# The last pass over the tokens moved beside the last eight expert blocks, on one Trainium2 core

### What is the reference?

```python
gate_scores = softmax(x @ Wg + bg)
topk_scores, topk_idx = top_k(gate_scores, 2)
topk_scores = topk_scores / (sum(topk_scores) + 1e-08)
...
for e in range(8):
    y = gelu(x @ W1[e] + b1[e]) @ W2[e] + b2[e]
    output = output + y * combine_w[..., e:e + 1]
...
g = silu(output)
x = x + s * g            # the kernel's output
```

### Which lines change?

The single blocks are now set between the pair blocks from block 17 on, so that the last eight blocks (31 to 38) are pairs, the "late" ones. The rows of the blocks before them go to `result1` and to a second copy, `other1`; both are filled with zeros ahead, in 16 steps (two stores of 512 KB each) during the first layer's experts. The last pass over all tokens runs beside blocks 31 to 35, on three buffers for `both` and five for `xs`. Rows of tokens in late blocks come out of that pass unfinished. Each late block finishes its own rows: it gathers the tokens' `x`, `s` and weights (`fin`) and the token's other result (`other`), combines them, and scatters the finished rows to the output after all plain stores have landed. A token with both choices in late blocks is written by both; the writes are in block order, so the later one holds. Silu is computed by tanh. Rows are gathered three blocks ahead in place of two.

```diff
+LATE, FIRST_SINGLE = 8, 17
+BLOCKS = [(2, 2 * n) for n in range(PAIR_SLOTS)]
+for n in range(SINGLE_SLOTS):
+    BLOCKS.insert(FIRST_SINGLE + 2 * n, (1, 2 * PAIR_SLOTS + n))
...
+EARLY, LAST = NSLOT - LATE, NSLOT - 1
...
+ZERO_ROWS = 4 * P
+ZERO_AT = [ex for ex in range(4, E0) if ex % GROUP != 2][:TOPK * T // ZERO_ROWS]
...
+XSR, BR = 5, 3
+XS_AT, LATE_ROWS_AT = CHUNKS + 1, CHUNKS + 2
+MIXED_AT = [[0], [1, 2], [3], [4, 5], [6, 7]]
+PUT_AT = {EARLY + 5: (0, 1), EARLY + 6: (2, 3, 4), EARLY + 7: (5, 6)}
...
     for n in range(NSLOT):
         ch = n + 1
-        if n + 2 < NSLOT:
-            add("load_rows1", n + 2)
+        if n + XR < NSLOT:
+            add("load_rows1", n + XR)
         add("w1", n)
...
-        add("w2", n)
+        if n > EARLY:
+            add("late_gate", n - 1)
+            add("late_rest", n - 1)
+        for q in MIXED_AT[n - EARLY] if EARLY <= n < EARLY + len(MIXED_AT) else ():
+            add("weigh", q)
+            add("mix", q)
+        for q in MIXED_AT[n - EARLY] if EARLY <= n < EARLY + len(MIXED_AT) else ():
+            add("gate1", q)
+            add("store", q)
+        for m in PUT_AT.get(n, ()):
+            add("late_put", EARLY + m)
+        if n >= EARLY:
+            add("late_scale", n)
+        if n < LAST:
+            add("w2", n)
+        else:
+            for j in range(2):
+                add("w2_last", j)
...
-        add("y1_out", n)
+        if n < LAST:
+            add("y1_out", n)
+        if EARLY <= n + 1 < NSLOT:
+            add("late_other", n + 1)
+        if EARLY <= n < LAST:
+            add("late_sum", n)
         if n + WR < NSLOT:
             add("load_weights", n + WR)
-        if n == XS_AT:
-            add("load_xs")
+        if XS_AT <= n < XS_AT + XSR:
+            add("load_xs", n - XS_AT)
+        if n + 1 == EARLY:
+            for q in range(BR):
+                add("load_both", q)
+        if n >= LATE_ROWS_AT:
+            for _ in range(min(SLOT_TILES[n], len(late_rows))):
+                add("late_rows", late_rows.pop(0))
+        if n + 2 == EARLY:
+            add("late_select")
...
# VectorE
+            elif what == "late_scale":
+                n, = at
+                i = n - EARLY
+                w.wait_ge(other_in[i % 2], 32 * (i // 2 + 1))
+                for j in range(2):
+                    tile = 2 * i + j
+                    e.tensor_scalar(other[:, i % 2, j, :], other[:, i % 2, j, :], other_weight[:, tile:tile + 1], None,
+                                    ALU.mult).then_inc(late_step, late_n.step())
...
+            elif what == "w2_last":
...
+                e.tensor_tensor(y1[:, LAST % YR, j, :], PS[:, u.bank, 0:D], b2[LAST % WR], ALU.add).then_inc(free[u.bank], 1)
+                w.wait_ge(free[u.bank], u.emptied)
+                late_sum(LAST, j)
+                late_rest(LAST, slice(j, j + 1))
...
# GpSimd
             elif what == "y1_out":
...
+                w.wait_ge(results_zeroed, 16 * 2 * len(ZERO_AT))
                 for j in range(SLOT_TILES[n]):
                     tile = SLOT_AT[n] + j
+                    for results in (result1, other1) if n < EARLY else (other1,):
+                        e.indirect_dma_start(
+                            out=results, out_offset=bass.IndirectOffsetOnAxis(ap=result_of[:, tile:tile + 1], axis=0),
+                            in_=y1[:, n % YR, j, :], in_offset=None, bounds_check=TOPK * T - 1,
+                            oob_is_err=False).then_inc(y_out[n % YR], 16)
...
+            elif what == "late_other":
+                n, = at
+                i = n - EARLY
+                wait_results1(w, n)
...
+                    e.indirect_dma_start(
+                        out=other[:, i % 2, j, :], out_offset=None, in_=other1,
+                        in_offset=bass.IndirectOffsetOnAxis(ap=other_of[:, tile:tile + 1], axis=0),
+                        bounds_check=TOPK * T - 1, oob_is_err=False).then_inc(other_in[i % 2], 16)
...
+        def late_put(n, j):
+            tile = 2 * (n - EARLY) + j
+            w.wait_ge(late_ready, tile + 1 if n == LAST else tile - j + 2)
+            wait_stored(w, QUARTERS)
+            if n > EARLY:
+                w.wait_ge(late_stored, 32 * (n - EARLY))
+            e.indirect_dma_start(
+                out=out, out_offset=bass.IndirectOffsetOnAxis(ap=put_of[:, tile:tile + 1], axis=0), in_=fin[:, tile, 0:D],
+                in_offset=None, bounds_check=T - 1, oob_is_err=False).then_inc(late_stored, 16)
...
# SyncE
+        def zero_results(ex):
+            nth = ZERO_AT.index(ex)
+            first = ZERO_ROWS * nth
+            w.wait_ge(filled, 4)
+            for results in (result1, other1):
+                e.dma_start(results[first:first + ZERO_ROWS, :].rearrange("(r p) d -> p r d", p=P),
+                            zeros[:, 0:D].unsqueeze(1).to_broadcast([P, ZERO_ROWS // P, D])).then_inc(results_zeroed, 16)
```

More of the change, by code:

```diff
@@ L501, in schedule1 @@
     add("rows_found")
-    for n in range(2):
+    for n in range(XR):
         add("load_rows1", n)
@@ L587, in build @@
     slot1 = place("slot1", [P, TOPK, NT], I32)
-    weight1 = place("weight1", [P, TOPK, NT])
+    weight1 = place("weight1", [P, NT, TOPK])
     token_of = place("token_of", [P, TILES1], I32)
@@ L736, in build @@
     xgT = place("xgT", [P, 2, KD, 2 * P])
+    late_result = place("late_result", [P, LATE_TILES])
+    second_choice = place("second_choice", [P, LATE_TILES])
+    first_choice = place("first_choice", [P, LATE_TILES])
+    other_f = place("other_f", [P, LATE_TILES])
+    token_f = place("token_f", [P, LATE_TILES])
+    other_of = place("other_of", [P, LATE_TILES], I32)
+    put_of = place("put_of", [P, LATE_TILES], I32)
+    by_choice = place("by_choice", [P, 2, 2, LATE_TILES])
+    own_weight = place("own_weight", [P, LATE_TILES])
+    other_weight = place("other_weight", [P, LATE_TILES])
     assert top[0] <= after_xn
@@ L740, in build @@
     y1 = place("y1", [P, YR, 2, D])
+    gate_late = place("gate_late", [P, 2, 2, D])
     assert top[0] <= late_base
     top[0] = late_base
[L743 to L749, removed]
+    xs = [place(f"xs{i}", [P, 2, 4, D]) for i in range(XSR)]
+    both = [place(f"both{i}", [P, TOPK, 4, D]) for i in range(BR)]
+    fin = place("fin", [P, LATE_TILES, FIN])
+    other = place("other", [P, 2, 2, D])
+    assert top[0] <= SBUF_END - 4 * (ROW + 6)
     const_in = signal("const_in")
@@ L1186, in tensor @@
                                      W2[n % WR][:, c, :], start=c == 0, stop=c == KF - 1)
+                m.then_inc(full[u.bank], 1)
+            elif what == "w2_last":
+                j, = at
+                u = use["w2_last", j]
+                fill_from(u)
+                for c in range(KF):
+                    w.wait_ge(gelu_done, KF * LAST + c + 1)
+                    m = e.matmul(PS[:, u.bank, 0:D], hT[:, LAST % 2, c, j * P:(j + 1) * P], W2[LAST % WR][:, c, :],
+                                 start=c == 0, stop=c == KF - 1)
                 m.then_inc(full[u.bank], 1)
@@ L1468, in owners, with late_sum, late_rest @@
             e.tensor_copy(slot_expert[:, :], owner_f[0:1, 0, :]).then_inc(owner_ready, 1)
+        late_n = Count()
+        def late_sum(n, j):
+            i = n - EARLY
+            tile = 2 * i + j
+            u = use["w2_last", j] if n == LAST else use["w2", n]
+            w.wait_ge(free[u.bank], u.emptied)
+            w.wait_ge(late_step, late_n.n)
+            e.scalar_tensor_tensor(out=other[:, i % 2, j, :], in0=y1[:, n % YR, j, :], scalar=own_weight[:, tile:tile + 1],
+                                   in1=other[:, i % 2, j, :], op0=ALU.mult, op1=ALU.add).then_inc(late_summed, 1)
+        def late_rest(n, some):
+            i = n - EARLY
+            tiles = slice(2 * i + some.start, 2 * i + some.stop)
+            z, gate = other[:, i % 2, some, :], gate_late[:, i % 2, some, :]
+            w.wait_ge(late_gated, tiles.stop)
+            e.scalar_tensor_tensor(out=z, in0=gate, scalar=1.0, in1=z, op0=ALU.add, op1=ALU.mult).then_inc(
+                late_step, late_n.step())
+            w.wait_ge(late_step, late_n.n)
+            e.scalar_tensor_tensor(out=z, in0=z, scalar=0.5, in1=fin[:, tiles, D:2 * D], op0=ALU.mult, op1=ALU.mult).then_inc(
+                late_step, late_n.step())
+            w.wait_ge(late_step, late_n.n)
+            m = e.tensor_tensor(fin[:, tiles, 0:D], fin[:, tiles, 0:D], z, ALU.add)
+            m.then_inc(late_ready, tiles.stop - tiles.start)
         def nyq_done():
@@ L1728, in vector @@
                 else:
-                    w.wait_ge(y1_out[n % YR], 16 * sum(SLOT_TILES[n % YR:n:YR]))
+                    w.wait_ge(y_out[n % YR], y1_landed(n % YR, n))
                 e.tensor_tensor(y1[:, n % YR, 0:tiles, :], PS[:, u.bank, 0:tiles * D].rearrange("p (j d) -> p j d", d=D),
                                 b2[n % WR].unsqueeze(1).to_broadcast([P, tiles, D]), ALU.add).then_inc(free[u.bank], 1)
[L1732 to L1751, removed]
```

(118 more changed lines are left out.)

140 lines of the change are left out of this document (90 added, 50 removed).

### Where does the old version spend its time?

The page is one execution under the profiler, slowest core; times in us unless marked ns, Lnnn a source line. Parts: engine busy times, 40 slices in busy tenths (PEclk is TensorE's granted clock), DMA queues, the critical chain, the costliest instruction groups (busy, mean ns, idle before and its releaser), DMA issues.

```text
span 1186.7 us, 16520 instructions
## 1 busy us (share of the span) xinstructions
PE 1037.3 (87%) x6152; PEld 889.7 (75%) x6152; DVE 641.3 (54%) x1379; ACT 525.6 (44%) x1078; POOL 369.0 (31%) x352
## 2 busy tenths in 40 slices
PE   3568999999999938886999999999999999999940
PEld 2347788888888825675877888888888888889830
DVE  7578776776777749685987556465400000000028
ACT  4324655554555456514454445444233323333445
POOL 1046445445545420003244132232223323222200
PEclk9779999999999978977999999999999999999975
DMA  9915134433444355262465335253555975555848
GB/s 298 264 59 168 51 106 122 145 105 111 131 126 121 118 190 179 103 261 93 161 256 218 119 111 195 103 193 123 199 202 201 358 297 199 202 204 194 321 142 284
DMA packets 100911, 208.65 MB, mean 176 GB/s; under 512 B 9850, under 2 KB 86150, under 8 KB 95840
## 3 DMA queue, kind: packets, MB, share of 16 engines
q1 hardware_dynamic: 89264, 176.27, 42.9%
q0 software_dynamic: 11568, 31.34, 7.9%
HBM read 159.86 MB, written 49.75 MB: 177 GB/s over the span
## 4 chain that ended last, share of the span: by engine, by line
PE 67%; DVE 13%; DMA 7%; ACT 6%; SPq 3%; issue 2%; POOL 1%; POOLq 0%; ACTq 0%; DVEq 0%
PE PS L1185 17%; PE PS L1175 15%; PE PS L1074 6%; PE PS L909 5%; PE PS L959 4%; PE PS L1013 3%; PE PS L968 3%; PE PS L1040 2%; PE PS L1084 2%; DMA xg<-xn_dram,token_of 2%; PE PS L1051 2%; PE PS L1026 2%; DMA Z<-z_dram 2%; SPq L2205 1%; SPq L2206 1%
## 5 line engine op out<-in xcount | busy, mean ns | idle before, releaser
L1175 PE MATMUL PS<-xgT,WE 128*128 128x256 f32 (+1 forms) x1248 | 259.4, 366 | 16.7 <-ACT xgT L1977 8.2
L1990 ACT ACTIVATE hT<-PS,WE 128x256 f32<-128x256 f32 (+1 forms) x312 | 140.1, 455 | 277.7 <-PE PS L1175 274.2
L1175 PEld LDWEIGHTS PS<-xgT,WE 128*128 128x128 f32 x1248 | 221.9, 193 | 47.4 <-ACT hT L1990 9.6
L1185 PE MATMUL PS<-WE,hT 128*128 128x256 f32 x1136 | 251.6, 379 | 0.0
L1185 PEld LDWEIGHTS PS<-WE,hT 128*128 128x128 f32 x1136 | 213.4, 190 | 27.7
L1730 DVE TENSOR_TENSOR y<-PS,WE 128x512 f32<-128x512 f32 (+1 forms) x39 | 25.1, 643 | 365.6 <-PE PS L1185 365.6
L2089 POOL DMA_INDIRECT result<-y,result_of x71 | 71.6, 1008 | 271.0 <-DVE y L1730 260.6
L2078 POOL DMA_INDIRECT xg<-xn_dram,token_of x71 | 74.0, 1042 | 141.3 <-DVE result_of L1646 119.9
L909 PE MATMUL PS<-XT,Wf 128*128 128x256 f32 x384 | 94.7, 405 | 0.0
L909 PEld LDWEIGHTS PS<-XT,Wf 128*128 128x128 f32 x384 | 76.7, 204 | 10.9
L2047 POOL TENSOR_TENSOR prob<-prob,row_sum 128x512 f32<-128x512 f32 x56 | 58.7, 1048 | 60.5 <-DVE row_sum L1380 60.2
(11 more groups left out here) (238 smaller groups left out, 1586.7 us busy)
## 6 DMA issues: line engine op xcount, KB each, us to landing
WE<-in_experts SPq DMA_DIRECT2D x39, 2180.0 KB, 9.0
wgu<-in_w_gate SPq DMA_DIRECT2D x32, 256.0 KB, 2.8
wgu<-in_w_up SPq DMA_DIRECT2D x32, 256.0 KB, 3.1
wdn<-in_w_down SPq DMA_DIRECT2D x32, 256.0 KB, 3.4
both<-result SPq DMA_DIRECT2D x16, 512.0 KB, 8.8
table<-zeros POOLq DMA_DIRECT2D x1, 5160.0 KB, 31.4
rows<-table SPq DMA_DIRECT2D x32, 129.0 KB, 3.2
X<-in_x SPq DMA_DIRECT2D x8, 512.0 KB, 8.7
```

The lines of the kernel that those rows point to most:

```text
L1175: m = e.matmul(PS[:, FIRST_H_BANK + nth % HR, 0:rows], W1[n % WR][:, k, c * P:(c + 1) * P], xgT[:, n % 2, k, 0:rows], start=k == 0, stop=k ...
L1185: m = e.matmul(PS[:, u.bank, j * D:(j + 1) * D], hT[:, n % 2, c, j * P:(j + 1) * P], W2[n % WR][:, c, :], start=c == 0, stop=c == KF - 1)
L1990: e.activation(hT[:, n % 2, c, 0:rows], PS[:, FIRST_H_BANK + (KF * n + c) % HR, 0:rows], ACT.Gelu_apprx_tanh, bias=b1[n % WR][:, c:c + 1], ...
```

### How fast was the old version?

| | before |
|---|---|
| time, median of 3 (us) | 1189.08 (1187.1 to 1189.3) |
| the profiled execution's own time (us) | 1188.85 |
| its span in the profile (us) | 1186.7 |
| PE busy (us, share) | 1037.3 (87%) |
| VectorE / ScalarE / GpSimd busy | 54% / 44% / 31% |
| DMA moved | 208.65 MB, mean 176 GB/s |
| granted TensorE clock, mean | 0.941 |

### What was predicted before the run?

TensorE was taken to set the pace up to 1140.0 us, with a 46.7 us tail behind it. The sum 1189.1 - 39 + 3 - 1 gave about 1152 us, set at 1150 for hidden costs, range 1143 to 1161.

### What happened to the run time?

The edit cost 0.67% of the run time.

The change made the kernel slower: 1196.58 us (median of 9 runs, 1192.02 to 1200.52) against 1188.14 us before (10 runs beside them, 1186.90 to 1190.27), a ratio of 1.0067 with a 95% interval of 1.0049 to 1.0085: slower by 0.7%, a small difference, but clear of the noise. The profiled execution took 1197.39 us, with a span of 1195.6 us.

A forecast was written before the change was run, and what follows sets the result against it.

The forecast's parts named there:

- tail of 7 to 8 us: Behind the last matmul: only the last block's vector steps, one indirect write and program end remain, in place of 46.7 us.
- late gathers may hold evictions: Last eight blocks: about 36 MB moving at 300 GB/s may make late gathers delay evictions, costing 0 to 3 us.
- strongest way to end slower: Late blocks: each eviction waits for scattered write, landing and gather, over 5 us in eight blocks, 1192 us; slower 0.04.
- 36 MB: Last eight blocks, 118 us: about 36 MB move, 300 GB/s against 350 when the engines are full.
- 2.07 us: Last indirect write in the tail: about 1 us to start and 2.07 us to land.
- The zeros: First layer's experts: zeroing 16.8 MB takes about 48 us of DMA time, mostly in idle share; cost 0 to 2 us.
- gathering ahead and mixing the singles: Gathering three ahead and mixing singles with pairs wins 0.7 us of the last 40 at most, perhaps 1 us before.
- VectorE's own work in blocks with two quarters: Two-quarter blocks: VectorE needs about 14 us where a pair block lasts about 14.7; three blocks may lose 1 us each.

### Why was the prediction wrong?

The prediction was 1150 us, faster, by a tail of 7 to 8 us in place of 46.7 and little loss before it; measured were 1196.58 us against 1188.14. Of the 46.6 us between forecast and measurement, about 25 lie in the last eight blocks and about 20 in the tail.

**The main cause.** In the last eight blocks the two engines that empty TensorE's PSUM banks have that step in their order behind one that waits for a DMA, and some of these waits last so long that TensorE finds its next bank still full. On VectorE the bias add, which frees `W2`'s PSUM bank, stood behind the scaling of gathered rows, and the gather waits for the landing of the block before: 20.7 us from bias add to bias add in block 34 against the 14.25 us of a block. On ScalarE the gelus, which free the banks of `W1`, stood behind the weighing, which waits for the pass's loads, 8.98 us of them at block 32. TensorE idled 18.7 us, ran slower behind the long waits, and ended 27.9 us later. This is shown, not only argued: with the scaling merely put behind the bias add, that wait fell from 14.9 to 2.1 us and 7.6 us came back (1188.97 us, level with before). With the gathers made independent of the late scatters, the finished rows of the first seven late blocks not written, and the pass put one block later behind its loads, the last matmul ended 22.3 us earlier (1145.6) and the kernel took 1160.92 us, on equally full DMA engines. That kernel leaves part of the result out. Of its last step alone, the pass put later, the eight blocks became 15.2 us shorter (132.8 to 117.6) and all 10.3 us of waits for the gelu went.

**The step that failed: "late gathers may hold evictions, 0 to 3 us".** It was mis-sized: 14.9 us of waits for the bias add, and with ScalarE's wait and the slow matmuls 27.7 us. ScalarE's wait for the pass's loads had no term at all; it cost 3.8 us here and 9.9 us once the gathers no longer waited for the late scatters, since the next of its waits then came to light. The prediction had the chain of scatter, landing and gather as its strongest way to end slower, with over 5 us in each of eight blocks and a time of 1192 us. That this is near the measured time is in part luck: all waits together, with the slow matmuls behind them, cost 3.5 us per block on average, and the rest of the loss is in the tail.

The bytes were counted about right (36 MB predicted for the last eight blocks, 35.4 moved: 250 GB/s over 141.8 us), but the time was taken from bandwidth, where the order mattered: a scatter's landing (5.44 us), a gather's (9.47 us) and GpSimd's starts follow each other in every block. The one landing that the prediction used, 2.07 us, is that of the last write, on idle engines. Beside the blocks of the kernel before (890 to 1080 us), the same writes and the gathers of rows, of the same size, have these medians to landing:

```profile
xg<-xn_dram,token_of POOLq DMA_INDIRECT x26, 6.2
result<-y,result_of POOLq DMA_INDIRECT x26, 7.6
```

These two make 13.8 us, and ahead of each stands the start of the pair's first transfer, about 1 us: an estimate of 15.8 us, over a block's 14.25 before any hand-over is counted. Without the pass the chain took 15.5 to 15.7 us a block.

**The tail of 7 to 8 us** was 27.7, the second step that failed. Only the steps of the last block were counted, and not GpSimd's order: writes of finished rows, each behind the landing of the one before, came ahead of the scatter and the gather that the last block needs. Of the 27.7 us, 10.8 went by until the gather for the last block had landed, and 6.2 lie behind the last transfer, which no row of before had shown. With those writes left out, the tail was 18.3 us; with the gathers from early results besides, 15.2. In these two, 9.7 us lie behind the last transfer, so the work ahead of it shrank by more than the tail did. The prediction's sum also has the last write's start of about 1 us twice: the 2.07 us to its landing begin with that start, both at 1141.25.

**What held.** The zeros, stored from 166 to 344 us, cost nothing that can be seen: TensorE is busy 99.58 of the 100 us from 200 on with them and 99.85 without, with the DMA share at 0.66 instead of 0.41, and from one matmul ahead of them (72.3 us, 70.1 before) to `W1` of block 0 it takes 490.1 us with and without. Block 31 starts at 1026.2 us as against 1026.0, though `W1` of block 0 started 2.2 us later in that execution (562.4 against 560.2), a lag that was there by 73 us. From block 0 to block 31 it takes 463.5 to 464.1 us in all seven kernels with the change and 465.8 in the one before (to the 1026.0 that is worked out); so gathering ahead and mixing the singles won some 2 us, near the 1 to 2 forecast. Which of the two did it was not tried. And VectorE's own work in blocks with two quarters costs under 1 us each: TensorE waited 0.9 us at most for the bias add once the waits for DMA were out, though a pair block lasts 14.25 us and not the 14.7 that the prediction took.

**Clock.** Behind the waits of 3.8, 6.2 and 5.3 us the granted clock of the block fell to 0.84 and 0.85, that is 1.2 GHz for a part; behind waits of 0.9 to 1.3 us it stayed at 1.00. In block 32, 20 matmuls took 7.50 us where 32 take 7.07. The Trainium skill (TensorE: Matmul & The Clock Gate, "What's actually happening") says that an idle TensorE falls back to half its clock; the trace agrees.

**Order.** The Trainium skill (PSUM — Partial Sum Buffer, "Engine vs sequencer instructions") calls the queues of ScalarE, VectorE and GpSimd strict FIFO. The traces agree: a wait moved from ahead of the bias add to behind it took 12.8 us of TensorE's waits for it away, of which 4.2 us came up again as waits for the gelu and for weights.

### What carries over to other kernels?

Before work is put beside a busy engine, write down for each engine in its own order what stands ahead of the step that frees the busy engine's buffers; a step that waits for a DMA belongs behind it, or a block later. Add up the whole loop from one freeing step to the next, landings and starts included, and compare it with the period of the busy engine: a loop of 15.5 us against 14.25 costs little, one of 20.7 costs its excess and the clock besides. And a tail is only as short as the queue of the engine that issues its last transfers.

### What did the runs show of the hardware?

The transfers were lengthened unequally. The pass's traffic brought the gathers from 2.8 to 4.3 us in the median, and to 9.47 us in block 34, but not the scatters (7.3 us without it, 6.9 with it). The scatter of 128 KB, issued at the same moment as the load of 2.18 MB of weights, landed in 7.3 us (median of 15) even without the pass; the write of finished rows, of the same size and with nearly idle engines, landed in 2.4 us. The Trainium skill (DMA: Bandwidth & Descriptors, "Anatomy of one DMA — SWDGE (gpsimd) path") gives a fixed 2.0 us and 436 GB/s, which for 128 KB makes an estimate of 2.3 us; the writes on idle engines agree, the scatters beside a load do not.

The kernels here that end on GpSimd's indirect writes end late. In the kernel before, whose last transfers are plain stores, the span ends about 0.7 us behind the last transfer (1186.0 to 1186.7). In the kernel after it is 6.2 us, and about the same in the three others with all 16 such writes; in the three with only two such writes it is 9.7 us. The rates of the kernel after from 1187 to 1195.6 us, in 40 slices:

```profile
DMA  0007800007400000000000000000000000000000
GB/s 0 0 0 267 324 19 0 0 0 267 153 0 0 0 0 0 0 0 0 0 0 0 0 0 0 0 0 0 0 0 0 0 0 0 0 0 0 0 0 0
```

Nothing moves behind the eleventh slice (1189.4 us). What fills these 6 to 10 us, and why it is longer with fewer writes, was not tried and stays open.
